# Graph attention with visits of 32 nodes that begin at any multiple of 16, and accumulators turned by TensorE

## What was changed

A visit still covers 32 nodes, but its window may begin at any multiple of 16. The lanes are ordered by half (which 16 of the 32 nodes), head and node, so that the lower 64 lanes always hold even blocks of 16 nodes and the upper 64 odd ones; for a window that begins at an odd block, each half goes to a different column of the accumulator. There are 209 visits a phase with a group and a window of their own, and the count is again rounded up to a multiple of 8. The add to the accumulator and the storing of the maximum become two instructions, one for each half of the lanes. The attention scores stand twice in a row of the table (row of 137 elements for 133). At the read-out VectorE scales the accumulators in place, TensorE turns each of them, and ScalarE copies the diagonal blocks from PSUM with bias and relu; before, VectorE and ScalarE copied the blocks and VectorE transposed them.

```diff
-RW = D + 1 + H
+RW = D + 1 + 2 * H
-        node_no = sb("node_no", [P, NW * W])
+        node_q = sb("node_q", [P, NQ * W], I16)
+        def column_of(eng, code, u):
+            q = code & 255
+            return nc.s_assert_within(q >> 1 if u else (q + 1) >> 1, 0, NW - 1, skip_runtime_bounds_check_because=MADE)
+        def lanes(u):
+            return slice(u * HALF, (u + 1) * HALF)
 # ScalarE
             def pick(l, m):
-                w = slice(W_AT[m], W_AT[m + 1])
-                act.wait_ge(s_done, l * PARTS + m + 1)
-                for h in range(H // 2, H):
-                    rows = slice(h * W, (h + 1) * W)
-                    last = act.copy(diag[rows, 0:(w.stop - w.start) * C].rearrange("p (w c) -> p w c", c=C),
-                                    acc_w[rows, w, h * C:(h + 1) * C])
-                last.then_inc(s_pick, 1)
+                for t in range(T_AT[m], T_AT[m + 1]):
+                    i = t - T_AT[m]
+                    act.wait_ge(s_turned, l * NT + t + 1)
+                    for h in range(H):
+                        rows = slice(h * C, (h + 1) * C)
+                        s = ps_part[i % 2][rows, :].rearrange("p (w h n) -> p h w n", h=H, n=S)[:, h]
+                        o = (h_fm[rows, t * P:(t + 1) * P] if l < L else diag_t[rows, i * P:(i + 1) * P])
+                        o = o.rearrange("p (w n) -> p w n", n=S)
+                        if l < L:
+                            last = act.activation(o, s, ACT.Relu if l < L - 1 else ACT.Identity, bias=bias_gat[rows, l:l + 1])
+                        else:
+                            last = act.copy(o, s)
+                    last.then_inc(s_h, 1)
 # TensorE
+            def turn_part(l, m):
+                for t in range(T_AT[m], T_AT[m + 1]):
+                    i = t - T_AT[m]
+                    pe.wait_ge(s_done, l * NT + t + 1)
+                    if i >= 2:
+                        pe.wait_ge(s_h, l * NT + t - 1)
+                    for k in range(H):
+                        last = pe.transpose(ps_part[i % 2][:, k * P:(k + 1) * P], acc_w[:, t * H + k, 0:D], ident[:])
+                    last.then_inc(s_turned, 1)
+                pe.wait_ge(s_h, l * NT + T_AT[m + 1])
 # VectorE
             def add(t, k, code):
                 k = (k - LAG_ADD) % Q
                 dve.wait_ge(s_sum, t)
-                s = acc[:, bass.ds(window_of(dve, code) * AW, AW)]
-                dve.scalar_tensor_tensor(s, s, fade[:, k:k + 1], ps_sum[0][:, 0:AW], ALU.mult, ALU.add).then_inc(s_added, 1)
+                for u in range(2):
+                    s = acc[lanes(u), bass.ds(column_of(dve, code, u) * AW, AW)]
+                    last = dve.scalar_tensor_tensor(s, s, fade[lanes(u), k:k + 1], ps_sum[0][lanes(u), 0:AW],
+                                                    ALU.mult, ALU.add)
+                last.then_inc(s_added, 1)
             def keep_max(b, code):
-                dve.tensor_copy(nmax[:, bass.ds(window_of(dve, code), 1)], nmax_new[:, b:b + 1])
+                for u in range(2):
+                    at = column_of(dve, code, u) * 2 + u
+                    dve.tensor_copy(nmax_q[lanes(u), bass.ds(at, 2)], nmax_new[lanes(u), b:b + 1].to_broadcast([HALF, 2]))
             def features(l, m):
-                diagonals(l, m, True)
-                dve.drain()
-                n = PART_TILES[m] * P
-                dve.tensor_scalar(h_fm[:, T_AT[m] * P:T_AT[m + 1] * P], diag_t[:, 0:n], bias_gat[:, l:l + 1],
-                                  relu_floor[:, l:l + 1], ALU.add, ALU.max).then_inc(s_h, 1)
+                w = slice(W_AT[m], W_AT[m + 1])
+                dve.drain()
+                dve.tensor_scalar(rden[:, w], acc_w[:, w, D:D + 1].rearrange("p w c -> p (w c)"), EPS_DEN, None, ALU.add)
+                dve.drain()
+                dve.reciprocal(rden[:, w], rden[:, w])
+                dve.drain()
+                for t in range(T_AT[m], T_AT[m + 1]):
+                    for k in range(t * H, (t + 1) * H):
+                        last = dve.tensor_scalar(acc_w[:, k, 0:D], acc_w[:, k, 0:D], rden[:, k:k + 1], None, ALU.mult)
+                    last.then_inc(s_done, 1)
+                for u in range(2):
+                    dve.memset(nmax_q[lanes(u), by_column(w.start, w.stop, u)], FLOOR)
 # VectorE, relation phase
             def add_plain(t, b, code):
                 dve.wait_ge(s_sum, t)
-                s = acc[:, bass.ds(window_of(dve, code) * AW, D)]
-                return dve.tensor_tensor(s, s, ps_sum[b][:, 0:D], ALU.add)
+                for u in range(2):
+                    s = acc[lanes(u), bass.ds(column_of(dve, code, u) * AW, D)]
+                    dve.tensor_tensor(s, s, ps_sum[b][lanes(u), 0:D], ALU.add)
```

More of the change, by code:

```diff
@@ L6 @@
 F32 = mybir.dt.float32
+I16 = mybir.dt.int16
 I32 = mybir.dt.int32
@@ L25 @@
 W = P // H
+S = W // 2
+HALF = P // 2
 J = 4
@@ L34 @@
 NW = NP // W
+NQ = 2 * NW
 Q = 8
@@ L64 @@
 VMAX = PAGES * PAGE
-assert RING * ITS == G and LAG_ADD + Q + 1 <= ROW_Q and T_AT[PARTS] == NT and PAD_DST // W + 1 < NW
+assert RING * ITS == G and LAG_ADD + Q + 1 <= ROW_Q and T_AT[PARTS] == NT and PAD_DST // W + 2 < NW
 assert (G - 1) * GE + 160 == E and all(n * (D + H) <= 512 for _, n in GROUPS)
@@ L93, in build @@
         ad_w = sb("ad_w", [P, L, H])
-        adx_now = sb("adx_now", [P, H, W])
+        adx_now = sb("adx_now", [P, P])
         bias_gat = sb("bias_gat", [P, L])
-        relu_floor = sb("relu_floor", [P, L])
         att_bc = sb("att_bc", [P, 2, L, D])
-        ad4 = sb("ad4", [P, NW])
-        nmax = sb("nmax", [P, NW])
+        ad_q = sb("ad_q", [P, NQ + 1])
+        nmax_q = sb("nmax_q", [P, NQ + 1])
         rden = sb("rden", [P, NW])
@@ L108, in build @@
         pe_w = sb("pe_w", [P, 2, J, P])
-        diag = sb("diag", [P, PT * P])
+        picked = sb("picked", [P, (PT + 1) // 2 * H, W])
+        picked_ad = sb("picked_ad", [P, (PT + 1) // 2 * H])
         diag_t = sb("diag_t", [P, PT * P])
@@ L186, in build @@
         s_sum = sem("s_sum")
-        s_pick = sem("s_pick")
+        s_turned = sem("s_turned")
         s_added = sem("s_added")
@@ L304, in _ @@
                                channel_multiplier=1).then_inc(s_const, 1)
-            pool.iota(vnum[:], [[1, ROW_Q]], base=-LAG_ADD, channel_multiplier=Q,
+            pool.iota(vnum[:], [[2, ROW_Q]], base=-2 * LAG_ADD, channel_multiplier=2 * Q,
                       allow_small_or_imprecise_dtypes=True).then_inc(s_const, 1)
-            pool.iota(node_no[:], [[1, NW * W]], base=0, channel_multiplier=0,
+            by_window = node_q[:].rearrange("p (w q n) -> p q w n", q=2, n=W)
+            pool.iota(by_window[:, 0], [[W, NW], [1, W]], base=0, channel_multiplier=0,
                       allow_small_or_imprecise_dtypes=True).then_inc(s_const, 1)
+            pool.iota(by_window[:, 1].rearrange("p w (u n) -> p w u n", u=2), [[W, NW], [-S, 2], [1, S]], base=W,
+                      channel_multiplier=0, allow_small_or_imprecise_dtypes=True).then_inc(s_const, 1)
             for k in range(3):
@@ L356, in rows_out @@
                 act.copy(stage[:, t:t + m, 0:D], rows[:, :, 0:D])
-                act.activation(stage[:, t:t + m, D + 1:RW], rows[:, :, D:D + H], ACT.Copy,
-                               scale=SHRINK).then_inc(s_tu, 1)
+                act.activation(stage[:, t:t + m, D + 1:RW].rearrange("p t (u h) -> p t u h", u=2),
+                               rows[:, :, D:D + H].unsqueeze(2).to_broadcast([P, m, 2, H]), ACT.Copy, scale=SHRINK).then_inc(s_tu, 1)
                 if n % 2 == 1:
@@ L593, in relation_part @@
             def relation_part(m):
-                pe.wait_ge(s_h, (L - 1) * PARTS + m + 1)
                 pe.wait_ge(s_mu, 2 * T_AT[m])
+                turn_part(L - 1, m)
                 for n, t, k in groups_of(m):
@@ L650, in result_part @@
                     pe.wait_ge(s_nu, 2 * PARTS + 2 * m)
+                turn_part(L, m)
                 for n, t, k in groups_of(m):
@@ L675, in next_targets @@
             def next_targets(l):
-                dve.tensor_copy(adx_now[:], ad_w[:, l, :].unsqueeze(2).to_broadcast([P, H, W]))
+                dve.tensor_copy(adx_now[:].rearrange("p (u h n) -> p u h n", u=2, h=H),
+                                ad_w[:, l, :].unsqueeze(1).unsqueeze(3).to_broadcast([P, 2, H, S]))
             def rows_set(k):
@@ L724, in _ @@
             dve.drain()
-            dve.tensor_single_scalar(mmi[:], mmi[:], 5, ALU.arith_shift_right)
+            dve.tensor_single_scalar(mmi[:, 0:2], mmi[:, 0:2], S.bit_length() - 1, ALU.arith_shift_right)
             dve.drain()
-            dve.tensor_copy(lo_cnt[:], mmi[:])
+            dve.tensor_copy(lo_cnt[:, 0:2], mmi[:, 0:2])
             dve.drain()
-            dve.scalar_tensor_tensor(lo_cnt[:, 2:4], lo_cnt[:, 2:4], 1.0, lo_cnt[:, 0:2], ALU.add, ALU.subtract)
+            dve.scalar_tensor_tensor(mm[:, 2:4], lo_cnt[:, 0:2], -float(S), mm[:, 2:4], ALU.mult, ALU.add)
+            dve.drain()
```

(85 more changed lines are left out.)

25 lines of the change are left out of this document (10 added, 15 removed).

## The program it belongs to

```python
def _gat_layer(h, src, dst, Ws, Wd, a_s, a_d, bias):
    xs = (h @ Ws).reshape(N, H, C);  xd = (h @ Wd).reshape(N, H, C)
    e = leaky_relu(sum(xs * a_s, -1)[src] + sum(xd * a_d, -1)[dst], 0.2)
    ex = exp(e - segment_max(e, dst)[dst])
    alpha = ex / (segment_sum(ex, dst)[dst] + EPS)
    return segment_sum(xs[src] * alpha[:, :, None], dst).reshape(N, H * C) + bias
# h = x; three layers, relu after the first two; x = layernorm(x + h)
def _L1_gnn_ref(h, W, bias_term, gate_weight, gate_bias, loop_weight, src, dst, rel):
    msg = einsum('ni,rio->rno', h, W)[rel, src] + bias_term[rel]
    gate = sigmoid(sum(msg * gate_weight[rel], -1) + gate_bias[rel])
    return relu(segment_sum(msg * gate[:, None], dst) + h @ loop_weight)
# x = layernorm(x + that)
```

## The kernel as it stood

| what | value |
|---|---|
| median of 3 runs | 4187.48 us (4185.45 to 4191.69) |
| the profiled execution | 4186.21 us, span 4184.1 us |
| granted TensorE clock, mean | 0.824 |
| TensorE matmul busy | 2630.2 us (63%) |
| VectorE busy | 2477.5 us (59%) |
| ScalarE busy | 1865.2 us (45%) |
| GpSimd busy | 2998.1 us (72%) |
| chain that ended last | GpSimd 49%, issue 22%, VectorE 8%, TensorE 8%, DMA 5% |

### Its profile

The page is one execution under the profiler, slowest core; times in us unless marked ns, Lnnn a source line. Parts: engine busy times, 40 slices in busy tenths (PEclk is TensorE's granted clock), DMA queues, the critical chain, the costliest instruction groups (busy, mean ns, idle before and its releaser), DMA issues.

```text
span 4184.1 us, 83440 instructions
## 1 busy us (share of the span) xinstructions
PE 2630.2 (63%) x17143; PEld 2349.0 (56%) x17144; DVE 2477.5 (59%) x7378; ACT 1865.2 (45%) x3847; POOL 2998.1 (72%) x3145
## 2 busy tenths in 40 slices
PE   3676666676566666666566677676764555555555
PEld 3666666566465656566555466565654445444554
DVE  7777666666566667666666677676773223232323
ACT  2666656565455656566456566565661000000000
POOL 6777777775677777777477777676744777777776
PEclk7999989998799998998889899898986556565656
DMA  4222222222222222222122322222221222121221
GB/s 102 54 54 58 55 58 54 59 55 46 47 55 58 55 54 59 54 58 55 39 55 54 85 55 54 79 54 80 54 56 41 53 53 56 52 56 52 56 52 47
DMA packets 124080, 238.08 MB, mean 57 GB/s; under 512 B 51710, under 2 KB 69739, under 8 KB 123956
## 3 DMA queue, kind: packets, MB, share of 16 engines
q0 software_dynamic: 100352, 211.74, 21.8%
q10 hardware_dynamic: 22908, 23.85, 1.8%
q1 hardware_dynamic: 696, 1.20, 0.1%
HBM read 216.77 MB, written 19.81 MB: 57 GB/s over the span
## 4 chain that ended last, share of the span: by engine, by line
POOL 49%; issue 22%; DVE 8%; PE 8%; DMA 5%; DVEq 4%; ACT 3%; SPq 1%; ACTq 0%; POOLq 0%
POOL ring L317 49%; DMA ring<-xtab,idx_gat 3%; PE bank L549 2%; DVE lmask L845 2%; PE bank L561 2%; PE bank L555 2%; ACT relu L391 2%; DMA ring<-gtab,idx_rel 1%; SPq L281 1%; DVEq L865 1%; DVE bank L839 1%; PE bank L619 1%; DMA gtab<-gmsg 1%; DVE nmax_old L868 1%; DVE nmax L857 1%
## 5 line engine op out<-in xcount | busy, mean ns | idle before, releaser
L317 POOL DMA_INDIRECT ring<-xtab,idx_gat x2352 | 2238.2, 952 | 820.4 <-issue 643.9
L549 PE MATMUL bank<-ident,lmask 128*128 128x128 f32 x3552 | 634.8, 306 | 901.6 <-DVE lmask L845 888.0
L561 PE MATMUL bank<-ring,pe_w 128*128 x7104 | 1029.0, 292 | 8.2 <-ACT pe_w L403 5.5
L549 PEld LDWEIGHTS bank<-ident,lmask 128*128 128x128 f32 x3552 | 417.1, 152 | 1065.8 <-DVE lmask L845 1046.5
L403 ACT COPY pe_w<-bank 128x512 f32<-128x512 f32 x888 | 520.5, 586 | 1048.3 <-PE bank L555 1012.7
L317 POOL DMA_INDIRECT ring<-gtab,idx_rel x784 | 745.6, 951 | 328.4 <-issue 222.7
L561 PEld LDWEIGHTS bank<-ring,pe_w 128*128 128x128 f32 x7104 | 952.7, 208 | 16.1 <-issue 10.8
L561 PE MATMUL bank<-ring,lmask 128*128 x2368 | 516.6, 398 | 463.4 <-DVE lmask L1053 463.0
L561 PEld LDWEIGHTS bank<-ring,lmask 128*128 128x128 f32 x2368 | 464.2, 297 | 516.1 <-issue 515.3
L845 DVE TENSOR_TENSOR lmask<-ring,bank 128x512 f32<-128x512 f32 x888 | 610.4, 687 | 204.6 <-issue 204.6
L876 DVE CUSTOM_DVE_ANT_0 nz<-bank,relu,nmax_old 128x512 f32<-128x512 f32 x888 | 660.7, 744 | 3.3 <-ACT relu L391 3.1
(11 more groups left out here) (140 smaller groups left out, 883.2 us busy)
## 6 DMA issues: line engine op xcount, KB each, us to landing
ring<-xtab,idx_gat POOLq DMA_INDIRECT x2352
gtab<-gmsg ACTq DMA_DIRECT2D x25, 512.0 KB, 2.7
ring<-gtab,idx_rel POOLq DMA_INDIRECT x784
xtab<-stage ACTq DMA_DIRECT2D x9, 399.0 KB, 4.8
x_nm<-in_x_dram ACTq DMA_DIRECT2D x2, 768.0 KB, 5.6
out_dram<-x_nm ACTq DMA_DIRECT2D x3, 384.0 KB
xtab<-stage ACTq DMA_DIRECT2D x3, 332.5 KB, 4.5
wr_sb<-in_L_gnn_W_dram ACTq DMA_DIRECT2D x1, 512.0 KB, 8.4
```

Of the source, the lines that this page charges most:

```text
L317: pool.indirect_dma_start(ring[:, g % RING, j, 0:width], None, table, bass.IndirectOffsetOnAxis(idx[:, g, j:j + 1], 0)).then_inc(s_row[g % ...
L549: last = pe.transpose(ps_scores[b][:, j * P:(j + 1) * P], lmask[:, b, j, :], ident[:])
L561: last = pe.matmul(bank[:, 0:width], lhsT=weights[:, b, j, :], rhs=ring_flat[:, bass.ds(slot * (J * RW) + j * RW, width)], start=(j == 0), ...
```

## Timing with the edit

The edit cost 1.9% of the run time.

The changed kernel takes 4266.06 us (median of 4 runs, 4265.70 to 4269.76) for 4189.52 us of the kernel before (4 runs): a ratio of 1.0186, 95% interval 1.0168 to 1.0203. It is slower by 76.5 us. In a second comparison it took 4258.16 us for 4185.83 us, a ratio of 1.0174 (1.0157 to 1.0191). The profiled execution took 4265.9 us, its span 4263.8 us, 79.7 us more than the span before.

The account below looks back on a forecast made before the run. The prediction took GpSimd's issue of the 3136 gathers as the bound, about 3920 us. Its terms: 4187 + 16 + 5 + 5 + 24 + 5 = 4242 us, less some ring stalls, 4235 us; range 4190 to 4272.

Parts of the forecast that it names:

- The gathers set the pace, so fewer visits bring nothing: GpSimd's issue in the attention phases: 3136 gathers neither fewer nor shorter, about 3920 us stay; fewer visits only add idle time.
- A visit of 3.15 us: Price of one visit after the change, for 2.6 us before, as adds and maxima are written in two halves.
- Two more padding visits, about +8 us at each of two ends: Phase ends: 209 visits pad to 216, two more padding visits, each longer; +16 us in the sum.
- The fourth read-out at visit 200 or 208: Fourth part's read-out: at 208 behind the last landing, some 12 us at each of four ends; weighted one half, +24 us.
- Third end +5 us, tail +5 us: End of the third phase and the kernel's tail: more and longer padding visits add 5 us at each.
- Longer read-outs, +5 us, less some of the 21 us of ring stalls: Read-outs: 5 us more of ring stalls and transposes; shorter catching up may save some of 21 us, 4242 to 4235.
- The way to a faster time, 4170 us by ring stalls gone and an earlier relation table: Strongest faster case: read-out at visit 200, no ring stalls, relation table sooner for want of backlog: 4170 us; faster 0.10.

## Looking back

### Why the prediction came out as it did

The main cause of the measured outcome: the change took work from where it was hidden and added work where nothing hides it. Between the last gather of a phase and the first of the next one, the kernel runs the visits that are left, the drain (the sums and adds that lag behind the last mask) and a read-out. With 209 real visits rounded up to 216 each attention phase ends with seven padding visits of 3.44 us, where 293 rounded up to 296 gave three of some 2.7 us. With the padding of the attention phases taken away the changed kernel ran in 4184.1 us, 74.0 us less; with the kernel before's taken away that one ran in 4162.4 us, 23.5 us less. So about 50 of the 72.3 us between the kernels are padding. The lower TensorE clock, a mean of 0.758 of full speed for 0.824, is not the main cause: without the padding the clock was 0.755 and the time that of the kernel before. Whether it has a part in the other 21.8 us is not shown; they also hold the dearer visit, the slower drain and the longer read-out.

**The gathers set the pace, so fewer visits bring nothing: right.** The prediction held that 3136 gathers at about 1.25 us stay, whatever the visits do. (Its own working gives 1.26 us for one with the waits for ring slots in it, and with that 3950 us, not 3920; the forecast does not hang on it, as it adds only what changes.) TensorE shed 355 us of busy time and ScalarE 368 us, and the mean gather stayed at 950 ns for 952. Only where visits are made too many does their number tell: the changed kernel with its windows at multiples of 32, and so 296 visits a phase, needed 4887.9 us.

**A visit of 3.15 us: too small.** The prediction took 2.6 us for a visit before and 3.15 us after, for the second add and the second store of the maximum; it is 3.44 us. With both made one instruction over 128 lanes a visit took 2.77 us and the kernel 44.5 us less. Two instructions over 64 lanes cost twice one over 128: the add takes 345 ns at 64 lanes and 344 at 128. So the two splits cost 3.44 - 2.77 = 0.67 us where the prediction had given 0.55, and 0.17 us, 2.77 for 2.60, had no term in it: the store of the maximum now has 0.22 us of idle time ahead of it, with one store as with two, where its address is worked out.

The page "VectorE: DVE Perf Modes" of the Trainium skill, in its section on the TRN2 errata, says that an operation with its source in SBUF pays a fixed extra latency per instruction, once for a large tile and again for each of many small ones. This case's trace agrees in kind: a store of the maximum over 64 lanes and two elements takes 166 ns (median), about as much as the old one over 128 lanes and one element, 154 ns.

**"Two more padding visits, about +8 us at each of two ends": the step that was mis-sized.** Of the last eight visits the prediction took five for padding before the change; it had read the six masks after the last landing as mostly padding, and three of them were real. It is four padding visits more, not two, and each at 3.44 us or more. At the end of the first phase padding grew from 8.2 to 26.2 us. With the drain and the read-out the waits for a table after the first two phases grew by 29.3 and 29.4 us, against the 8 us given (14 us with the half-weighted read-out).

**The fourth read-out at visit 200 or 208: it came at 200.** The prediction gave +24 us for the even chance that the read-out of the fourth part falls behind the landing of the phase's last gathered rows. It did not, as sixteen visits are left after it, as before. But it is not free either: VectorE then waited 9.39 us for TensorE, which had itself stood idle for 3.4 us behind ScalarE's copies in this read-out. The last real mask came 14.5 us after the last gather for 10.6 before; how much of these 3.9 us is the read-out and how much the dearer visits between is not shown. That +24 us was not earned, and it stood in for part of what the padding cost. The sum, 4235 us, came within 31 us of the measured 4266, inside the range, with one term too small and another that did not occur: in that the forecast was lucky.

**Third end +5 us, tail +5 us: about half of what they cost.** The prediction gave 5 us to the wait for the relation table after the third phase and 5 us to the end of the kernel. With the read-out of the fourth part at half weight that makes 11 us each. They grew by 10.5 and 12.3 us. At the third end all fifteen remaining masks already lay behind the last landing before the change, so the count there did not change: padding took the place of real visits, and the dearer visit alone gave 49.7 - 39.5 = 10.2 us. In the relation phase, whose padding no run removed, there are seven padding visits for three, and the last read-out has eight copies of ScalarE in it; with one copy a tile for four the stretch behind the last gather fell from 33.4 to 30.4 us. How the rest of its 12.3 us divides is not shown.

**Longer read-outs, +5 us, less some of the 21 us of ring stalls: about nothing.** A ring stall is a wait of GpSimd for a free slot of the ring while VectorE reads a part out. The stalls in the third phase were 10.44 + 10.53 = 21.0 us and are 6.44 + 6.85 + 6.58 = 19.9 us. They were there to be had, though: with one ScalarE copy a tile for four they fell from 22.4 us in the changed kernel's second profile to 5.5 us, and the kernel's time by 34.4 us.

**The way to a faster time, 4170 us by ring stalls gone and an earlier relation table: not taken.** Neither happened. The ring stalls were 19.9 us for 21.0, and the relation table came later, not sooner, as its wait of 99.5 us for 88.9 shows.

### What to carry to other kernels

Where one engine's stream sets the pace and stops at phase ends, price a change by what it does between the last item of one phase and the first of the next: the remainder of a rounded-up count times the price of an iteration, the drain, the read-out. Work out that remainder from the real count before and after; 209 of 216 and 293 of 296 decided here more than 209 for 293. With the last loop body cut to the visits that are real, the changed kernel ran in 4184.1 us and not in 4258.2. And price a split over lanes as twice the instruction, plus its address arithmetic, not as twice a half.

### What the runs showed of the hardware

The number of lanes hardly enters the time of an instruction. On ScalarE the copy with bias of the read-out took 360 ns (median) over 32 lanes and 367 ns over 128; on VectorE the add took 344 ns over 128 lanes and 345 ns over 64.

A slow partner costs TensorE more than the wait. In the read-out of five tiles at the end of the first phase TensorE's ten table products took 2.57 us, after ScalarE's twenty copies had held its transposes back; with five copies the transposes ran without a gap and the same products took 1.39 us. In five of the six read-outs of six tiles in the first two phases, twelve products took 3.01 us behind four copies a tile and 1.62 us behind one. TensorE's rows of the changed kernel in its second profile:

```profile
1002.56 1.09 PE L613 MATMUL bank<-ident,acc 128*128 128x128 f32 x4 [0.80 <-ACT h_fm L406]
1004.06 1.09 PE L613 MATMUL bank<-ident,acc 128*128 128x128 f32 x4 [0.41 <-ACT h_fm L406]
...
1008.46 2.57 PE L534 MATMUL bank<-w_gat,h_fm 128*128 128x132 f32 x10 [1.82 <-ACT h_fm L406]
```

and with one copy a tile:

```profile
999.42 4.50 PE L613 MATMUL bank<-ident,acc 128*128 128x128 f32 x20 [4.48 <-DVE acc L961]
1004.37 1.39 PE L534 MATMUL bank<-w_gat,h_fm 128*128 128x132 f32 x10 [0.46 <-ACT h_fm L406]
```

With four copies a tile the granted clock was 0.50 of full speed from 1000 to 1008.4 us, the lower of its two levels (1.2 of 2.4 GHz), with TensorE busy for 5.0 of these 8.4 us, and it was still 0.50 while the products ran (1008.5 to 1011 us). With one copy it was 0.51 from 999.5 to 1004.3 us, with TensorE busy for 4.4 of these 4.8 us, and 1.00 while the products ran (1004.4 to 1005.75 us): the upper level, at near twice the speed.
